# Second cross-attention with 32-row score tiles, keys read in place, and the weighing of two key tiles in one stretch

## What was changed

Both passes use the 32 rows of one head alone: the stationary operand of the second pass is a 32 x 128 piece of the keys where they lie, the moving one 32 x 512 of the queries where they lie, so the block-diagonal copies and all the copies of key and value tiles by DMA are gone. In the first pass the operands change places: 128 queries are stationary, 512 keys move, and VectorE reduces two banks along the keys to one number for each query and head, so that there are 13 chunks of keys for each of 4 query blocks (52 steps a pair) and no running maximum to be turned. The weighing reads its values in place; it is done for two key tiles in one stretch, in every second step. The rings are 3 banks for the second pass, 2 x 2 banks for the first and 12 tiles of exponentials, and the last pair has no wider ones. All loops of the stage are unrolled. (Repeated identical assignments on the host side are dropped as well.)

```diff
@@ cross_attention_1
-    E_RING, M_RING, P_RING, Q_RING = 3, 2, 6, 3
+        heads = [outer.sb(f"heads{g}", [P, T]) for g in range(G)]
-            q_diag = [ph.sb(f"q_diag{b}", [P, GH, BANK], F32R) for b in range(Q_RING)]
-            def put_on_diagonal(pool, p):
...
+            M_SLOTS, E_RING, P_RING = 2, 3, 12
+            QT = BANK // P
+            MC = -(-S // BANK)
+            M_GROUPS = QT * MC
+            LAG = 6
+
+            part_max = [ph.sb(f"part_max{b}", [P, GH * QT * MC]) for b in range(2)]
             probs = [ph.sb(f"probs{r}", [P, BANK]) for r in range(P_RING)]
...
+            max_hi = ph.sb("max_hi", [GH * QT, P], F32R)
+            max_lo = ph.sb("max_lo", [GH * QT, P], F32R)
             banks = ph.ps("banks", [P, 8, BANK])
...
+            ps_m = [banks[:, 2 * r:2 * r + 2, :] for r in range(M_SLOTS)]
+            ps_e = [banks[:, 2 * M_SLOTS + r, :] for r in range(E_RING)]
             ps_o = banks[:, 7, :]
             sums_cleared = ph.sem("sums_cleared")
...
             e_ready = ph.sem("e_ready")
             m_ready = ph.sem("m_ready")
             exp_done = ph.sem("exp_done")
             max_done = ph.sem("max_done")
             pv_done = ph.sem("pv_done")
...
             max_found = ph.sem("max_found")
...
             hi_ready = ph.sem("hi_ready")
...
             max_placed = ph.sem("max_placed")
             heads_kept = ph.sem("heads_kept")
 
...
+            STEPS = M_GROUPS * (PAIRS + 1) + LAG + 1
+
+            def max_group(t):
+
+                return divmod(t, M_GROUPS) if t < PAIRS * M_GROUPS else None
+
+            def exp_group(t):
+
+                p, k = divmod(t - M_GROUPS - LAG, M_GROUPS)
+                return (p, k) if 0 <= p < PAIRS and k < KT else None
+
+            def turned_pair(t):
+
+                p, r = divmod(t, M_GROUPS)
+                return p - 1 if r == 1 and 1 <= p <= PAIRS else None
+
+            def units_before(t):
+
+                turns = (t - 2) // M_GROUPS if t >= 2 else 0
+                return 2 * min(t, PAIRS * M_GROUPS) + min(turns, PAIRS)
+
+            def queries(p):
+                return p // 2, slice(p % 2 * BANK, (p % 2 + 1) * BANK)
 
             with ph.block() as block:
...
 
                 @block.gpsimd
                 def _(pool):
...
+                    for p in range(PAIRS):
+                        g, at = queries(p)
+                        pool.wait_ge(max_done, units_before((p + 1) * M_GROUPS + 1) + 1)
                         for j in range(GH):
                             for r, part in enumerate((max_hi, max_lo)):
                                 row = j * ROWS + 3 * HD + r
                                 pool.dma_start(
...
+                                    q_heads[g][row:row + 1, at].bitcast(F32).rearrange("p (a q) -> p a q", q=P),
+                                    part[j * QT:(j + 1) * QT, :].bitcast(F32)).then_inc(max_placed, 16)
 
                 @block.tensor
                 def _(pe):
...
+                    def exp_scores(p, k, j):
+                        g, at = queries(p)
+                        rows = slice(j * ROWS, (j + 1) * ROWS)
+                        n = (p * KT + k) * GH + j
+                        if n >= E_RING:
+                            pe.wait_ge(exp_done, n - E_RING + 1)
+                        nc.tensor.matmul(ps_e[n % E_RING], keys[rows, g, k * P:(k + 1) * P], q_heads[g][rows, at],
+                                         start=True, stop=True).then_inc(e_ready, 1)
+
+                    def max_scores(p, r, h, n):
+                        g, at = queries(p)
+                        i, c = divmod(r, MC)
+                        q = slice(at.start + i * P, at.start + (i + 1) * P)
+                        cut = slice(c * BANK, min((c + 1) * BANK, S))
+                        if n >= M_SLOTS:
+                            pe.wait_ge(max_done, n - M_SLOTS + 1)
+                        for b in range(2):
+                            rows = slice((2 * h + b) * ROWS, (2 * h + b + 1) * ROWS)
+                            last = nc.tensor.matmul(ps_m[n % M_SLOTS][:, b, 0:cut.stop - cut.start],
+                                                    q_heads[g][rows, q], keys[rows, g, cut], start=True, stop=True)
+                        last.then_inc(m_ready, 1)
+
+                    def turn_maxima(p, n):
+                        pe.wait_ge(max_found, p + 1)
+                        pe.wait_ge(max_done, n - M_SLOTS + 1)
+                        nc.tensor.transpose(ps_m[n % M_SLOTS][:, 0, 0:P], neg_max[:, :], consts["ident"][:, :])\
+                            .then_inc(m_ready, 1)
+
+                    def weigh(p, k):
+                        a = p * KT + k
+                        pe.wait_ge(exp_done, (a + 1) * GH)
+                        if k == 0 and p:
+                            pe.wait_ge(heads_kept, p)
                         for j in range(GH):
...
+                            h = p // 2 * GH + j
+                            last = nc.tensor.matmul(ps_o[j * ROWS:j * ROWS + VC, :], values4[:, k, h, :],
+                                                    probs[(a * GH + j) % P_RING][:, :], start=k == 0, stop=k == KT - 1,
                                                     skip_group_check=True)
                         last.then_inc(pv_done, 1)
 
...
                     pe.wait_ge(sums_cleared, 1)
...
+                    for t in range(STEPS):
+                        m, e, before = max_group(t), exp_group(t), exp_group(t - 1)
+                        n = units_before(t)
+                        if turned_pair(t) is not None:
+                            turn_maxima(turned_pair(t), n)
+                            n += 1
+                        if e:
+                            if e[1] == 0:
+                                pe.wait_ge(max_placed, (e[0] + 1) * 128)
+                            exp_scores(*e, 0)
+                            exp_scores(*e, 1)
+                        if m:
+                            max_scores(*m, 1, n)
+                        if before and (before[1] % 2 or before[1] == KT - 1):
+                            if before[1] % 2:
+                                weigh(before[0], before[1] - 1)
+                            weigh(*before)
+                        if e:
+                            exp_scores(*e, 2)
+                            exp_scores(*e, 3)
+                        if m:
+                            max_scores(*m, 0, n + 1)
 
                 @block.scalar
                 def _(act):
...
+                    for n in range(PAIRS * KT * GH):
+                        act.wait_ge(e_ready, n + 1)
+                        if n >= P_RING:
+                            act.wait_ge(pv_done, (n - P_RING) // GH + 1)
+                        nc.scalar.activation(probs[n % P_RING][:, :], ps_e[n % E_RING], ACT.Exp, scale=scale)\
+                            .then_inc(exp_done, 1)
 
                 @block.vector
                 def _(dve):
...
+                    def part_of(p):
+                        return part_max[p % 2][:, :].rearrange("p (j i c) -> p j i c", i=QT, c=MC)
+
+                    def reduce_unit(p, r, h, n):
+                        i, c = divmod(r, MC)
+                        dve.wait_ge(m_ready, n + 1)
+                        nc.vector.tensor_reduce(part_of(p)[:, 2 * h:2 * h + 2, i, c],
+                                                ps_m[n % M_SLOTS][:, :, 0:min(BANK, S - c * BANK)], AX, ALU.max)\
+                            .then_inc(max_done, 1)
+
+                    def find_maxima(p, n):
+                        dve.wait_ge(max_done, n)
+                        nc.vector.tensor_reduce(neg_max[:, 0:GH * QT],
+                                                part_max[p % 2][:, :].rearrange("p (k c) -> p k c", c=MC), AX, ALU.max,
+                                                negate=True).then_inc(max_found, 1)
+
+                    def split_maxima(p, n):
+                        dve.wait_ge(m_ready, n + 1)
                         if p:
...
                             dve.wait_ge(max_placed, p * 128)
...
+                        turned = ps_m[n % M_SLOTS][0:GH * QT, 0, 0:P]
+                        nc.vector.tensor_copy(max_hi[:, :], turned).then_inc(hi_ready, 1)
                         dve.wait_ge(hi_ready, p + 1)
...
+                        nc.vector.tensor_tensor(max_lo[:, :], turned, max_hi[:, :].bitcast(F32), ALU.subtract)\
+                            .then_inc(max_done, 1)
 
                     def keep_heads(p):
...
+                        g, at = queries(p)
+                        dve.wait_ge(pv_done, (p + 1) * KT)
+                        nc.vector.tensor_copy(heads[g][:, at], ps_o).then_inc(heads_kept, 1)
 
                     dve.wait_ge(cleared, 1)
                     nc.vector.memset(ps_o, 0.0).then_inc(sums_cleared, 1)
...
+                    for t in range(STEPS):
+                        m, before = max_group(t), exp_group(t - 1)
```

(131 more changed lines are left out.)

100 lines of the change are left out of this document (removed).

## The program it belongs to

```python
q = query @ Wq.T            # query: layer norm of x, 1024 x 128
k = key @ Wk.T              # key = value = the context, 6404 x 128
v = value @ Wv.T
q, k, v = split_heads(q), split_heads(k), split_heads(v)   # 16 heads of 8
scores = jnp.einsum('bhsd,bhtd->bhst', q * 128 ** -0.5, k)
weights = jax.nn.softmax(scores, axis=-1)
heads = jnp.einsum('bhst,bhtd->bhsd', weights, v)
out = heads.transpose(0, 2, 1, 3).reshape(b, -1, 128) @ Wo.T
```

## The kernel as it stood

| what | value |
|---|---|
| median of 3 runs | 2452.48 us (2451.36 to 2455.83) |
| span of the profiled execution | 2450.9 us |
| TensorE busy with matmuls | 2283.1 us (93%) |
| VectorE busy | 1760.0 us (72%) |
| ScalarE busy | 1475.8 us (60%) |

### Profiler output for the unedited kernel

The page is one execution under the profiler, slowest core; times in us unless marked ns, Lnnn a source line. Parts: engine busy times, 40 slices in busy tenths (PEclk is TensorE's granted clock), DMA queues, the critical chain, the costliest instruction groups (busy, mean ns, idle before and its releaser), DMA issues. The chain is left out here.

```text
span 2450.9 us, 45518 instructions
## 1 busy us (share of the span) xinstructions
PE 2283.1 (93%) x12457; PEld 1463.1 (60%) x12458; DVE 1760.0 (72%) x2358; ACT 1475.8 (60%) x2828; POOL 55.4 (2%) x108
## 2 busy tenths in 40 slices
PE   7999999989998987966999999999999999999993
PEld 5888888857997875623555554555555555555332
DVE  6888888866665544899777777777777777777007
ACT  5777777746564321600566666666666666666994
POOL 0000000000000001000000000000000000000000
PEclk9999999999998997998899999999999999999995
DMA  4000000000000110110212112121121121111110
GB/s 132 7 7 6 6 6 6 0 3 1 0 0 27 32 51 26 53 29 26 52 50 52 49 50 52 50 51 50 49 52 51 47 54 49 47 50 45 37 35 23
DMA packets 193558, 86.60 MB, mean 35 GB/s; under 512 B 76181, under 2 KB 189210, under 8 KB 193242
## 3 DMA queue, kind: packets, MB, share of 16 engines
q1 hardware_dynamic: 190426, 83.59, 12.7%
q0 software_dynamic: 3072, 2.24, 0.4%
HBM read 21.98 MB, written 0.52 MB: 9 GB/s over the span
## 5 line engine op out<-in xcount | busy, mean ns | idle before, releaser
L1771 DVE TENSOR_TENSOR ca1s_run_max<-ca1s_banks,ca1s_run_max 128x1024 f32<-128x1024 f32 x800 | 938.3, 1218 | 228.0 <-PE ca1s_banks L1652 227.6
L1723 ACT ACTIVATE ca1s_probs<-ca1s_banks 128x512 f32<-128x512 f32 x1530 | 793.1, 603 | 502.0 <-PE ca1s_banks L1645 499.9
L1652 PE MATMUL ca1s_banks<-ca1s_q_diag,ca1s_max_key_tile 128*128 128x512 f32 x1632 | 642.4, 409 | 50.3 <-DVE ca1s_run_max L1771 37.8
L1645 PE MATMUL ca1s_banks<-ca1s_q_diag,ca1s_key_tile 128*128 128x512 f32 x1632 | 658.4, 420 | 1.5 <-ACT ca1s_probs L1723 1.4
L1645 PEld LDWEIGHTS ca1s_banks<-ca1s_q_diag,ca1s_key_tile 128*128 128x128 f32 x1632 | 301.7, 188 | 401.5 <-ACT ca1s_probs L1723 327.6
L1624 PE MATMUL ca1s_banks<-ca1s_probs,ca1s_value_tile 128*9 128x512 f32 x3060 | 408.7, 595 | 0.2 <-issue 0.2
L1652 PEld LDWEIGHTS ca1s_banks<-ca1s_q_diag,ca1s_max_key_tile 128*128 128x128 f32 x1632 | 303.1, 192 | 153.3 <-DVE ca1s_run_max L1771 64.4
L400 ACT ACTIVATE sa_turned_hi<-sa_ps_turn 128x512 fp32r<-128x512 f32 x256 | 139.3, 596 | 121.3 <-PE sa_ps_turn L281 121.2
L434 DVE TENSOR_REDUCE sa_neg_max<-sa_ps_scores 128x1 f32<-128x1024 f32 x128 | 155.6, 1216 | 45.1 <-PE sa_ps_scores L271 45.1
L492 DVE TENSOR_TENSOR sa_turned_lo<-sa_ps_turn,sa_turned_hi 128x512 fp32r<-128x512 f32 x256 | 163.6, 680 | 2.4 <-ACT sa_turned_hi L400 2.4
L362 ACT ACTIVATE sa_probs<-sa_ps_scores,sa_neg_max 128x1024 f32<-128x1024 f32 x128 | 142.6, 1114 | 4.8 <-DVE sa_neg_max L434 4.8
(11 more groups left out here) (368 smaller groups left out, 2387.1 us busy)
## 6 DMA issues: line engine op xcount, KB each, us to landing
ca1s_max_key_tile<-ca1s_keys SPq DMA_DIRECT2D x408, 64.0 KB, 1.8
ca1s_key_tile<-ca1s_keys SPq DMA_DIRECT2D x408, 64.0 KB, 1.8
ca1s_value_tile<-ca1s_values SPq DMA_DIRECT2D x408, 18.0 KB, 1.7
ca1k_ctx<-in_ctx_t SPq DMA_DIRECT2D x17, 192.0 KB, 2.4
early_ctx_t<-in_ctx_t SPq DMA_DIRECT2D x1, 3202.0 KB, 11.8
sa_w<-in_w_heads SPq DMA_DIRECT2D x16, 192.0 KB, 2.4
moe_w_in<-in_w_moe_in SPq DMA_DIRECT2D x8, 352.0 KB, 3.2
ca1s_q_diag<-ca_q_heads POOLq DMA_DIRECT2D x32, 64.0 KB, 2.2
```

The costliest lines, as they stand in the source:

```text
L1645: nc.tensor.matmul(score_bank(e, s, j), key_tile[s][:, :], q_diag[e % Q_RING][:, j, :], start=True, stop=True).then_inc(e_ready, 1)
L1652: last = nc.tensor.matmul(max_slot(m, s, j // 2)[:, j % 2, :], max_key_tile[s][:, :], q_diag[m % Q_RING][:, j, :], start=True, stop=True)
L1723: nc.scalar.activation(prob_slot(e, s, j), score_bank(e, s, j), ACT.Exp, scale=scale)\
L1771: nc.vector.tensor_tensor(run, max_slot(m, s, half), run, ALU.max)\
```

## On the chip

The kernel now needs 8.4% more time.

The changed kernel takes 2658.23 us (median of 4 runs, 2655.82 to 2659.16) against 2451.94 us before in the same comparison: a ratio of 1.0836, 95% interval 1.0821 to 1.0851. It is 206 us slower. The span of its profiled execution is 2655.3 us.

What follows compares the result with a forecast made beforehand. It took a chain of weighing, next score and six exponentials to bound the kernel: 1171 us for eight pairs against 1205 us before. The 34 us gain plus some 5 us for dropped copies gave 2412 us, between 2345 and 2475 us.

Steps and rivals of the forecast that it cites:

- TensorE stops being the bound, because 32-row matmuls run side by side.: In the changed stage, TensorE, busy 148.70 of 150 us, stops setting the pace: score matmuls 0.23 us apart become overlapping 32-row tiles.
- A chain binds instead: the weighing of two tiles, the next score, then six exponentials, 5.8 us for two tiles.: In the changed stage: a wait of some 2.7 us, then six exponentials at 0.52 us; 2.87 us a tile.
- The weighing of two tiles takes 1.96 us.: The chain's weighing term on TensorE, from one tile's 0.98 us to the next matmul in the profile before.
- the forecast's 1171 us for these stretches: Eight pairs of 51 tiles at 2.87 us each in the changed stage, against 1205 us before.
- It ends slower if the tiles don't overlap, or if the clock falls because TensorE idles more.: Losing case for the changed stage: about 6.4 us for two tiles, kernel about 2550 us; chance of slower 0.24.
- The weighing of two tiles together starves ScalarE for longer than a clock-free sum would allow: Theory from the follow-up experiments: weighing two tiles in one stretch costs the time, the clock a side effect; no chance given.
- The wide rings that the last pair loses: In the last pair, 2.21 us a tile before with wide rings (113 us) becomes 2.87 us; included in the sum.

## Review

### Why the prediction was wrong

The forecast was 2412 us, 40 us faster than before; measured were 2658 us, 206 us slower. The main cause is TensorE's granted clock. It was 1.00 in the steady state before and is 0.76 after the change, and the part at half clock falls on the weighing that ScalarE waits for. The changed kernel's own trace has the price: two tiles took 5.39 us in a period at a clock of 1.00, and 7.04 us in one at a mean of 0.75, with the same number of matmuls and exponentials.

What lowers the clock is shown in part. The rows of the score matmuls are one condition: with every score matmul on the same 32 rows the kernel, which then leaves out three of four heads, took 3118 us at a clock of 0.57 to 0.60; with every one on all 128 rows, and with smaller exponentials, it leaves out the separation of the heads and took 2487 us at 1.00. The weighing of two tiles in one stretch is another: with the 32-row matmuls kept and one tile weighed in every step, the clock was 0.84 to 0.93 in the steady state.

- *TensorE stops being the bound, because 32-row matmuls run side by side.* Right as far as it went: score matmuls on different row groups start 0.01 us apart, where they were 0.23 us apart before. The Trainium skill, "TensorEngine Tiling (Array Packing)", section "Theoretical Speedup", gives up to four times for dimensions of 32 or less; the trace agrees that they overlap, by those 0.01 us, and no run here measures the factor.
- *A chain binds instead: the weighing of two tiles, the next score, then six exponentials, 5.8 us for two tiles.* The chain was right. At a clock of 1.00 it is shorter than forecast: the weighing begins 3.02 us behind the first exponential, the next scores 1.84 us behind that, and ScalarE goes on 0.53 us later, 5.39 us together.
- *The weighing of two tiles takes 1.96 us.* This is the term that failed. It was read from a row at a clock of 1.00, and the clock was carried over to a stage whose other matmuls had been changed. In the period of 7.04 us the next scores start 3.18 us behind the weighing's start (1.84 us at full clock), and ScalarE's gap is 3.02 us (1.38 us). The exponentials take 1425 us from the first to the last; 204 stretches of two tiles at 5.40 us would take 1102 us. So the clock costs some 320 us, an estimate from two periods. The miss is only 246 us because the forecast's 1171 us for these stretches was some 70 us too long at full clock. The two errors offset each other in part, which is luck.
- *It ends slower if the tiles don't overlap, or if the clock falls because TensorE idles more.* The clock was named, but priced at about 2550 us, as matmuls that no longer overlap and not as a weighing of twice the length, and with the wrong reason. TensorE was busy 138.88 of 150 us at a clock of 0.76 after the change; with all score matmuls on the same 32 rows it was busy 149.60 of 150 us at 0.60; with one tile weighed in every step it was busy only 21.87 of 26.47 us at 1.00. The Trainium skill, "TensorE: Matmul & The Clock Gate", section "HAM oscillation — how this bites in real kernels", tells of a clock that falls again and again in the waits between bursts of matmuls. The trace agrees on the oscillation, about once in 7 us; that waiting causes it here, no run shows.
- *The weighing of two tiles together starves ScalarE for longer than a clock-free sum would allow* was the rival tried after the result. At the same clock of 1.00 it holds for 0.05 us a tile: 2.65 us with one tile weighed in every step, 2.70 us paired. With one tile weighed in every step the kernel took 2500 and 2529 us, 130 to 158 us less than the change, because its clock was higher in the steady state. It too ends slower than before: in its last pair, at 0.50, a tile takes 4.02 us.
- *The wide rings that the last pair loses* were in the sum at 51 x (2.87 - 2.21) = 34 us. In the last pair after the change 164 exponentials took 150 us, 3.66 us a tile and 74 us more than before, at a clock of 0.68.

What stays open is what the clock goes by. On 128 rows it fell too, to 0.50, while the maxima of the first pair ran alone. How much added work, and of which kind, holds it at 1.00 is open as well. Four 128-row matmuls in two tiles held it at 0.91 to 1.00 in the steady state and cost as much as they gave (2686 us); two gave 0.69 to 0.74 and 2865 us, worse than none; twice the 32-row matmuls gave 0.88 to 0.90 and 2644 us. None is a way back under 2452 us.

### What to carry to other kernels

A duration read from a profile belongs to the clock in its row. When a change makes TensorE's matmuls narrower, work the sum out a second time with the unchanged matmuls at half clock, and ask on which of them another engine waits. Look first for periods of the same work at either clock in the trace at hand: they give the price of the clock without a further run. Fewer rows side by side save TensorE time at a given clock, and can cost the clock. Here, with two tiles weighed in one stretch, matmuls of four times the rows were 171 us faster than the narrow ones (2487 against 2658 us, in a kernel that leaves out the separation of the heads); with one tile weighed in every step the narrow ones took 2.65 us a tile at full clock, against 3.06 us before the change.

### What the runs showed of the hardware

TensorE can be busy all the time and still have a mean granted clock of 0.60: with every score matmul on the same 32 rows it was busy 149.60 of 150 us.

The clock can stand at either level for nearly the same work. While the maxima of the first pair ran alone, from 1050 to 1150 us, the kernel before stood at 0.97. With all score matmuls of the change on 128 rows the mean there was 0.59, with 1.00 from 1055 to 1065 us and 0.50 from 1070 us on. Both had 128 rows and nearly the same count (177 matmuls and 165), though operands and order were not the same; what made the difference is not shown.

One and the same loop can also stay at either level for many turns. With one tile weighed in every step and the first pass beside it, ten tiles in a row took 2.65 us each at a clock of 1.00, and from 2157 us on eleven in a row took 4.03 us each at 0.50:

```profile
2160.00:2190.00 30.00, 28.02 (x121) 6.96 (x117) 17.70 (x15) 15.11 (x30) 0.00 (x0) 0.50 0.00 0
```
